# Graph layer behind a layernorm: low parts of h move from Pool to VectorE, every second scaling moves from VectorE to ScalarE

### Which function is being tuned?

```python
def reference(x, adj, bias, gumbel):                # x: 64 x 128 x 1024
    h = relu(layernorm(x, axis=-1))
    xp = transpose(h, (2, 0, 1))                    # node, batch, t
    # a 1024 x 1024 mask from the similarity of the nodes and the gumbel noise,
    # weights `struct` from common neighbours of the symmetric mask
    W = adj_of_nodes * struct
    deg = W.sum(axis=0)
    dinv = where(deg > 0, deg ** -0.5, 0)
    Wn = dinv[:, None] * W * dinv[None, :]
    xw = einsum('nbt,to->nbo', xp, weight)          # weight is the (128, 128) input `adj`
    out = einsum('sd,sbt->dbt', Wn, xw) + bias
    return x + transpose(out, (1, 2, 0))
```

### Which lines change?

Pool makes the low parts of h only for batches 2 to 5; from batch 6 on VectorE makes them. VectorE scales only the even batches out of PSUM; ScalarE scales the odd ones, in eight blocks of 128 columns, each with its own scale per partition. ScalarE's call for h of batch 4 moves ahead of the loop over pairs, and that for h of the next even batch from the loop's start to the end of the turn before. VectorE's list has another order in every pair, and the scaling of each odd batch is gone from it.

```diff
+FIRST_LOW = 6
 ...
-            for b in range(4, B):
+            for b in range(4, FIRST_LOW):
                 low_h(b, b % 2)                      # Pool
 ...
+            def scale_odd(b):                        # ScalarE
+
+                p = b // 2
+                act.wait_ge(y_done, b + 1)
+                act.wait_ge(left_lo_ready, left_count(p - 1, P4, LO_ORDER))
+                for c in range(S):
+                    mul = act.activation(z[:, (A21, A22)[c // KS], c % KS * P:c % KS * P + P],
+                                         y_bank(b)[:, c * P:c * P + P], ACT.Copy, scale=dinv_y[:, c:c + 1])
+                mul.then_inc(y_ready, 1)
 ...
             high_next(0, HI_ORDER[2:])
+            high_fixed(4)
             for p in range(1, PAIRS - 1):
-                high_fixed(2 * p + 2)
                 keep_u1(p)
                 high_fixed(2 * p + 3)
                 keep_u2(p)
 ...
                 keep_u4(p)
+                scale_odd(2 * p + 3)
                 if even_of_couple(p):
                     high_sums(p + 1)
                 high_next(p, HI_ORDER[2:])
+                if p < PAIRS - 2:
+                    high_fixed(2 * p + 4)
 ...
-            def scale_y(b):                          # VectorE, both batches
+            def scale_even(b):                       # VectorE, the even batch alone
 ...
+            def low_h(b):
+
+                dve.wait_ge(h_hi_ready, b - 1)
+                dve.tensor_tensor(h_lo[:, b % 2], h[:], h_hi[:, b % 2], ALU.subtract).then_inc(h_lo_ready, 1)
 ...
-            def even_pair(p):
+            def even_pair(p, more=True):
 
                 add_q1(p)
+                low_h(2 * p + 3)
                 seed_e(p)
-                scale_y(2 * p + 2)
-                low_left(p + 1, P1)
+                scale_even(2 * p + 2)
                 add_quarters(p + 1)
                 sum_c22(p)
-                scale_y(2 * p + 3)
                 low_a22(p + 1)
-                low_sums(p + 1)
-                add_left(p + 1, S3)
+                low_left(p + 1, P1)
                 first_free(p)
                 scale_c(p, P3, BANK_A, first_slot(p), 1, c12_ready)
+                add_left(p + 1, S3)
+                low_sums(p + 1)
                 add_left(p + 1, S1)
                 add_left(p + 1, S2)
                 add_left(p + 1, S4)
                 low_left(p + 1, P7)
+                scale_c(p, P4, BANK_E, 2, 0, c21_ready)
                 low_left(p + 1, P6)
-                scale_c(p, P4, BANK_E, 2, 0, c21_ready)
                 low_left(p + 1, P5)
                 low_left(p + 1, P3)
                 low_left(p + 1, P4)
+                if more:
+                    low_h(2 * p + 4)
                 add_x(1, p)
 
             def odd_pair(p):
 
                 add_q6_q7(p)
+                low_h(2 * p + 3)
                 seed_e(p)
-                scale_y(2 * p + 2)
+                scale_even(2 * p + 2)
                 add_q5(p)
                 low_left(p + 1, P1)
                 low_left(p + 1, P2)
                 sum_c22(p)
-                scale_y(2 * p + 3)
+                scale_c11(p - 1)
+                scale_c11(p)
                 add_left(p + 1, S3)
                 add_left(p + 1, S1)
                 add_left(p + 1, S2)
-                add_left(p + 1, S4)
                 first_free(p)
                 scale_c(p, P3, BANK_A, first_slot(p), 1, c12_ready)
-                scale_c11(p - 1)
-                scale_c11(p)
                 low_left(p + 1, P7)
+                add_left(p + 1, S4)
+                low_left(p + 1, P6)
+                low_left(p + 1, P5)
                 add_x(0, p - 1)
+                scale_c(p, P4, BANK_E, 2, 0, c21_ready)
                 add_x(0, p)
-                low_left(p + 1, P6)
-                scale_c(p, P4, BANK_E, 2, 0, c21_ready)
-                low_left(p + 1, P5)
+                low_h(2 * p + 4)
                 low_left(p + 1, P3)
+                add_x(1, p)
                 low_left(p + 1, P4)
-                add_x(1, p)
```

More of the change, by code:

```diff
@@ L1067, in _ @@
             dinv_rows = dinv_y[:].unsqueeze(2).to_broadcast([P, S, P])
-            def scale_y(b):
+            def scale_even(b):
                 dve.wait_ge(y_done, b + 1)
[L1071 to L1074, removed]
+                of = z[:, A11:a12_place(b // 2) + 1:a12_place(b // 2)]
                 dve.tensor_tensor(of.rearrange("p e (c n) -> p e c n", n=P),
@@ L1284, in single_pair @@
                 sum_c22(p)
-                scale_y(2 * p + 3)
+                sum_right_quarters(QT3)
+                sum_right_quarters(QT1)
                 add_left(p + 1, S3)
@@ L1292, in single_pair @@
                 add_x(0, p)
-                sum_right_quarters(QT3)
-                sum_right_quarters(QT1)
                 low_left(p + 1, P6)
@@ L1379, in _ @@
                 odd_pair(p + 1)
-            even_pair(PAIRS - 2)
+            even_pair(PAIRS - 2, more=False)
             last_pair(PAIRS - 1)
```

### What does the profiler show before the change?

One profiled execution on the slowest core, in us unless ns is written; L12 is line 12 of the kernel. 1 busy time (PEld: TensorE's weight loads), 2 busy tenths in 40 slices (PEclk: granted clock), 3 DMA queues, 4 the chain that ended last, 5 costly groups with the idle time before them and its releaser, 6 DMA issues.

```text
span 853.6 us, 13435 instructions
## 1 busy us (share of the span) xinstructions
PE 801.2 (94%) x5027; PEld 445.6 (52%) x5027; DVE 791.7 (93%) x1158; ACT 466.3 (55%) x625; POOL 214.7 (25%) x233
## 2 busy tenths in 40 slices
PE   2999989999899999999999999999999999999997
PEld 1444564535555555555555555555555555555554
DVE  6999787998999999999999999999999999999996
ACT  3999658984454545454545454545454545454531
POOL 3777560002121212121212121212121212121210
PEclk9999999999999999999999999999999999999999
DMA  9999920023123131314131414141414141414012
GB/s 344 420 420 423 424 89 2 2 98 106 68 72 127 71 127 69 130 67 132 64 134 63 137 59 139 58 141 55 143 54 145 51 148 50 149 50 149 25 75 98
DMA packets 29103, 110.50 MB, mean 129 GB/s; under 512 B 2920, under 2 KB 3056, under 8 KB 28016
## 3 DMA queue, kind: packets, MB, share of 16 engines
q1 hardware_dynamic: 28896, 109.66, 34.7%
q10 hardware_dynamic: 144, 0.00, 0.0%
HBM read 76.09 MB, written 33.56 MB: 128 GB/s over the span
## 4 chain that ended last, share of the span: by engine, by line
PE 46%; DVE 42%; issue 5%; ACT 4%; POOL 2%; DMA 1%; SPq 0%; DVEq 0%; ACTq 0%; POOLq 0%
PE ps L1541 35%; DVE result L1228 10%; DVE left L1113 8%; PE ps L1574 5%; DVE halves L882 4%; DVE halves L874 4%; DVE result L1198 2%; DVE z L1075 2%; POOL noise L573 2%; PE ps L1514 2%; PE ps L1516 2%; PE ps L1515 2%; DVE result L1214 1%; DVE z L1099 1%; DVE result L1216 1%
## 5 line engine op out<-in xcount | busy, mean ns | idle before, releaser
L1541 PE MATMUL ps<-right,left 128*128 128x512 f16 x2328 | 518.5, 379 | 2.6 <-ACT u L730 0.7
L1541 PEld LDWEIGHTS ps<-right,left 128*128 128x128 f16 x2328 | 226.5, 98 | 258.4 <-DVE result L1198 3.6
L585 POOL TENSOR_TENSOR h_lo<-h,h_hi 128x1024 f16<-128x1024 f32 x62 | 136.9, 2207 | 557.0 <-ACT h_hi L655 557.0
L696 ACT CAST left<-z 128x512 f16<-128x512 f32 x202 | 120.1, 617 | 209.1 <-DVE z L1090 99.3
L1113 DVE TENSOR_TENSOR left<-z,left 128x512 f16<-128x512 f32 x202 | 158.9, 823 | 11.2 <-ACT left L696 10.9
L1228 DVE SCALAR_TENSOR_TENSOR result<-result,bias_sb,x 128x1024 f32<-128x1024 f32 (+1 forms) x65 | 135.3, 2099 | 0.2
L651 ACT ACTIVATE h<-x,norms 128x1024 f32<-128x1024 f32 x62 | 76.9, 1240 | 44.2 <-POOL h_lo L585 43.9
L1514 PE MATMUL ps<-w_hi,h_hi 128*128 128x128 f16 x496 | 86.3, 219 | 0.0
L1515 PE MATMUL ps<-w_lo,h_hi 128*128 128x128 f16 x496 | 86.3, 219 | 0.0
L1516 PE MATMUL ps<-w_hi,h_lo 128*128 128x128 f16 x496 | 86.3, 219 | 0.0
L1397 PE MATMUL ps<-x_most,ident 128*128 128x512 f32 x166 | 74.6, 611 | 11.9 <-ACT x_most L613 11.9
(11 more groups left out here) (177 smaller groups left out, 810.8 us busy)
## 6 DMA issues: line engine op xcount, KB each, us to landing
x<-in_x_dram SPq DMA_DIRECT2D x64, 512.0 KB, 4.2
out_dram<-result SPq DMA_DIRECT2D x63, 512.0 KB, 2.8
x_most<-in_x_dram SPq DMA_DIRECT2D x27, 1024.0 KB, 17.9
x_most<-in_L_gnn_gumbel_dram SPq DMA_DIRECT2D x8, 1024.0 KB, 20.9
x_end<-in_x_dram SPq DMA_DIRECT2D x4, 1024.0 KB, 19.4
x_most<-in_x_dram SPq DMA_DIRECT2D x2, 256.0 KB, 3.3
x_most<-in_x_dram SPq DMA_DIRECT2D x1, 512.0 KB, 6.1
dinv_row<-dinv_dram SPq DMA_DIRECT2D x1, 512.0 KB, 4.2
```

The lines of the kernel that those rows point to most:

```text
L585: pool.tensor_tensor(h_lo[:, parity], h[:], h_hi[:, parity], ALU.subtract).then_inc(h_lo_ready, 1)
L696: act.copy(left[:, parity, k, 0], z[:, place_in_z(p, of)]).then_inc(left_hi_ready, 1)
L1541: mm = pe.matmul(bank(BANK[k]), left[:, p % 2, k, left_part, i * P:i * P + P], right[:, right_half, i, RIGHT[k]], start=(k in OPENS and n ...
```

### How fast was the old version?

| | |
|---|---|
| median of three runs | 857.47 us (856.73 to 857.57) |
| the profiled execution | 855.36 us, span 853.6 us |
| granted TensorE clock | 0.999 |
| PE busy | 801.2 us (94%) |
| DVE (VectorE) busy | 791.7 us (93%) |
| ACT (ScalarE) busy | 466.3 us (55%) |
| POOL (GpSimd) busy | 214.7 us (25%) |
| chain that ended last | PE 46%, DVE 42%, issue 5%, ACT 4% |

### What was expected?

The prediction took TensorE as the bound, with its wait for VectorE's add_q1 all that could be won: 857.5 - 24.5 = 833.0, plus 1 us for new small waits, gives 834 us, range 830 to 845.

### Did it help?

Faster: a run takes 3.3% less time than it did.

| | before | after |
|---|---|---|
| median | 857.10 us (4 runs, 856.01 to 857.57) | 828.85 us (4 runs, 828.43 to 829.90) |
| the profiled execution, span | 853.6 us | 828.1 us |
| first to last matmul record of the products (166.4 to 848.5; 167.6 to 822.7) | 682.1 us | 655.1 us |
| VectorE busy | 791.7 us (93%) | 743.9 us (90%) |
| ScalarE busy | 466.3 us (55%) | 529.3 us (64%) |

The kernel became faster: ratio 0.9674, 95% interval 0.9657 to 0.9691. The pair stage got 27.0 us shorter. The profiled execution of after began that stage 1.2 us later and took 0.3 us more behind it, so the spans differ by 25.5 us only; it was the slowest of the four runs after, and the profiled one of before (855.36 us) was faster than all four before. What sets those 1 to 2 us between runs was not studied.

The account below looks back on a forecast made before the run.

Parts of the forecast that it names:

- one kind of wait: TensorE's steady stage: only the even pairs' quarter product Q2 waits, for VectorE's add_q1; a faster VectorE can win only that.
- The price of that wait: TensorE's idle time before the even pairs' quarter product: 24.5 us in all, 1.6 us in each of 15 couples.
- 1 us for new waits: Allowance added to the forecast sum for new small waits: 833.0 us became 834 us.
- Pool's collisions with VectorE: VectorE steps meeting a Pool operation take 1.9 us more; three per couple, about 5.7 us, would vanish.
- The sum of VectorE's work over a couple: VectorE's list per couple: +4.9 low parts, -2.4 scalings, -5.7 collisions, net -3.2 us, more than the 1.6 us lateness.
- ScalarE's scaling: ScalarE gets two scalings per couple, eight blocks of 349 to 388 ns each, at most 3 us per batch.
- ScalarE's idle half: Half of ScalarE's time was idle before the change, given beside the scalings it takes over.
- S3 being at most 1 us late: In the odd pair S3 starts up to 1 us later; P3's half still comes before TensorE finishes P4 (2.6 us).

### Why the direction was right, the size short and the reason wrong

**The main cause.** The kernel became 28 us faster (857.1 to 828.85 us) because VectorE's `add_q1` came in time for TensorE's quarter product in all 15 couples of pairs. The new order of VectorE's list is enough for that: with that order alone, Pool still making the low parts of h and VectorE both scalings, the kernel took 829.4 us. The list had been late because Pool's passes over h and h_hi held up VectorE's own steps: with those passes cut from 1024 to 128 columns, and nothing else changed, it took 827.9 us (one run). The move of the low parts brings `add_q1` in time too, but in the old order it makes another wait, and the kernel took 845.8 us; the move of the scalings alone made it slower, 878.8 us.

**Which wait goes, and that TensorE bounds the rest: right.** The prediction read one kind of wait from the profile before, 24.5 us in 15 couples, and said that a faster VectorE could win only that. Afterwards the chain is TensorE for 91% of the span, and every kernel that removed the wait without making another one ended between 827.9 and 829.4 us.

**The price of that wait: too small, and this put the time outside the range.** The sum took the 24.5 us of idle time in the profile's row as the whole price, added 1 us for new waits and set 830 us as the lower end. The price was 27.0 us, the difference in time from the first to the last of the products (682.1 to 655.1 us). A couple went from 42.79 to 41.03 us, 1.76 us, where the row shows 1.60 us idle: matmuls that follow each other start 0.055 us apart, while the record of the last before the wait lasts 0.22 us, and this overlap of 0.16 us is lost too. It makes 2.4 us in 15 couples. No new wait came. The forecast of 834 us was 5.2 us too high: 2.5 us for the price of the wait, 1 us for new waits, 0.4 us as the sum began at 857.5 us and the median of four runs is 857.1 us, and 1.3 us outside the products or between executions, whose cause is open. No single one of them is as large as the 4 us between the forecast and its lower end; without the 2.5 us the time would have been inside the range.

**Pool's collisions with VectorE: right.** The prediction said that steps take 1.9 us more where they meet a pass of Pool. The addition of x fell from 2.1 us on the mean to 1.3 us with the low parts on VectorE in the old order, and to 1.4 us with Pool's passes cut short. The timing fits an exclusive hold: before, Pool's pass ended at 470.02 us and the addition of x that began beside it at 467.93 us ended at 471.10 us, which is 1.08 us behind the pass, about what it takes alone (1.27 us). It goes both ways: in the kernel with the new order alone a pass of Pool that takes 2.13 us took 3.31 us beside VectorE's addition of x. The Trainium skill, "SBUF — State Buffer", section "SBUF: two separate sides", says that a VectorE instruction with two SBUF inputs and a GpSimd instruction that reads SBUF exclude each other for the whole instruction; by that rule, the traces agree. The steps of VectorE that read one operand from PSUM and one from SBUF show no such growth: beside a pass of Pool, in all 15 couples of the kernel before, an addition took 0.69 to 0.70 us and a scaling 1.22 us, as elsewhere.

**The sum of VectorE's work over a couple: the wrong account.** The prediction summed a couple (four low parts come, 4.9 us; two scalings go, 2.4 us; the collisions go, 5.7 us) and concluded that this net of -3.2 us was what made `add_q1` early. With the low parts alone moved the kernel took 845.8 us, only 10 us less than the 855.7 us of the kernel before, run beside it: `add_q1` was then in time, but the low part that now stands behind it, with a wait of 0.92 us for its h, made the even pair's scaling of product P3 about 1 us late, and TensorE waited 14.7 us for that. With the scalings alone moved it took 878.8 us, 23 us more. There the collisions all stayed, S3 waited 1.51 us for ScalarE in the odd pair, and in the even pair the low parts of the quarter sums waited 1.76 us for a cast that stood behind the scaling in ScalarE's list; the rest was mostly TensorE's clock. With both moves undone but the order kept it took 829.4 us; both moves without the order were not run. A sum per couple cannot show this: three of Pool's four passes in a couple met a step that they slowed, but only two of them lay ahead of `add_q1`, and the third one cost TensorE nothing: with the new order alone it still took 3.15 us for an addition of x, and TensorE had no wait. What counted was the stretch of VectorE's list from the odd pair's `sum_c22` to `add_q1`: 18.1 us before, 15.9 us with the new order alone, 14.7 us with the whole change. The limit is about 16.3 us, an estimate from the kernel with the new order alone, where the stretch took 15.9 us and `add_q1` was done (465.14 us) 0.5 us before the quarter product began (465.64 us).

**The order was not costed at all.** The new order was known as part of the change, but the prediction gave it no term. It makes the same steps, so it looks free of effect; but it makes S3 and S4 later, ScalarE's casts follow them and h follows the casts, 2.1 us later in the stretch than before. Pool's first pass starts that much later and is then held up by VectorE for 1.2 us, so its second pass starts behind `add_q1`, 16.7 us into the stretch and not 13.4 us. One of two collisions leaves the stretch, about 1.9 of the 2.2 us that it got shorter. That this shift of Pool's pass, rather than some other effect of the order, is the cause rests on the timelines; no run moved the pass by itself. The same order also puts the even pair's scaling of P3 ahead of S3 and the low parts of the quarter sums: with the low parts on VectorE and the old order TensorE waited 14.7 us for it, with the new order for nothing (828.6 us).

**ScalarE's scaling: harmless, for a reason that was not given.** At 2.17 us a batch it was under the estimate of 3 us. It brought nothing either: given back to VectorE in the changed kernel, the time was 828.6 us against 828.85 us. The prediction trusted in ScalarE's idle half and in S3 being at most 1 us late. It was the new order that made it harmless: with Pool's low parts and the old order the same move cost 23 us, with Pool's low parts and the new order nothing (828.3 us). The new order puts `scale_c11` (odd pair) or the scaling of P3 (even pair) between `sum_c22` and S3, and the low parts of the quarter sums behind S3, so that VectorE has other work while ScalarE scales and casts.

### What carries over to other kernels?

Where VectorE is late and Pool works beside it, look in the timeline for VectorE's steps that last longer than their likes, and ask which of Pool's passes fall into the stretch before the late step; moving a pass out of that stretch by order alone (829.4 us) was worth nearly as much here as cutting the passes short (827.9 us), and more than giving the work to VectorE in its old order (845.8 us). Cost a reordering by the stretch that ends in the wait, not by the sum of an engine's work, and name the next wait that lies a microsecond behind. The idle time in TensorE's row understates a wait by the tail of the last record, so the spacing of a periodic step is the better price.

### What did the runs show of the hardware that was not expected?

- A wait can cost TensorE its clock as well: where the odd scalings alone were moved, TensorE was idle for 1.94 us and then ran for 4 us at a granted clock of 0.56 and 0.59, about 1.7 us lost. In six of 15 couples the 4 us behind this wait show a mean granted clock of 0.57 to 0.66, in the other nine 1.00, although the waits were as long (1.93 to 1.95 us in both groups, but for the first wait, 2.51 us, which is one of the six). In the kernel before the 4 us behind each of the 15 waits show 1.00, behind the first one too, which lasted 2.16 us. The Trainium skill, "TensorE: Matmul & The Clock Gate", Part 1, says that the gate follows how busy the engine has been. By that rule the clock can fall behind a wait, and in six couples the trace agrees; what sets the other nine apart was not studied.
- The time that VectorE stands blocked by Pool is inside the duration of its instruction: 791.7 us busy before and 719.6 us with Pool's passes cut short, for the same work of VectorE. So some 72 us of what the page counts as 93% busy were waiting, and a little more, as the addition of x still took 1405 ns on the mean there, against 1291 ns with no pass of Pool beside it.
